# Gated linear attention with a mixture-of-experts block: one query projection moved behind the first scores, and layer-norm steps moved by one slot

### What does this kernel compute?

```python
# attention: B = 16, T = 512, D = 128, H = 8 heads
q = _l2norm((x @ Wq).reshape(Bb, Tt, H, DK))
k = _l2norm((x @ Wk).reshape(Bb, Tt, H, DK))
v = (x @ Wv).reshape(Bb, Tt, H, DV)
alpha = jax.nn.sigmoid(x @ Wg).reshape(Bb, Tt, H, DK)
def step(S, qkva):
    q_t, k_t, v_t, a_t = qkva
    S = a_t[..., None] * S + k_t[..., None] * v_t[:, :, None, :]
    o_t = jnp.einsum('bhkv,bhk->bhv', S, q_t)
    return (S, o_t)
...
x = _layernorm(x + attention(x) @ Wo)
x = _layernorm(x + ffn(x))      # linear, swiglu, mixture of 8 experts (top 4) + shared, linear, swiglu
```

### What does the change do?

In slots 0, 1 and 2 of a batch only the first query projection stays in front of the level-1 scores. The second one now comes between the two groups of transposes of k, as it already does in slot 3, and the first key projection comes behind the second group of transposes. ScalarE takes the second query tile after the first square. The layer-norm variance of the batch before moves from slot 2, level 3, to slot 1, level 5 (in front of `clamp_sums(P + 1, 1)`), GpSimd's power from slot 2 to slot 1, and the application from slot 3 to slot 2, level 3.

```diff
@@ gpsimd body
-                    if p == 2 and not first:
+                    if p == 1 and not first:
                         ln_rstd(b - 1)
@@ tensor body
                     if has_next and p < NP - 1:
-                        for n in range(HP):
-                            project(next_p, P + 1, wq, n)
+                        project(next_p, P + 1, wq, 0)
                     scores(par, P, 1)
...
                             project(next_p, P + 1, wq, 0)
                             transposes_of_k(1 - par, P - 1, 1)
-                            project(next_p, P + 1, wq, 1)
-                        project(next_p, P + 1, wk, 2)
+                        project(next_p, P + 1, wq, 1)
                     if has_prev and not (has_next and p == NP - 1):
                         transposes_of_k(1 - par, P - 1, 1)
                     if has_next:
+                        project(next_p, P + 1, wk, 2)
                         sums_of_squares(P + 1, 0, 0, n_x)
@@ scalar body
                         take_tile(1 - par, P + 1, 0)
-                    if has_next and p < NP - 1:
-                        take_tile(1 - par, P + 1, 1)
                     if has_prev:
                         take_kT(P - 1, 1 if p == NP - 1 else 0)
                     if has_next:
                         square(1 - par, P + 1, 0)
-                        if p == NP - 1:
-                            take_tile(1 - par, P + 1, 1)
+                        take_tile(1 - par, P + 1, 1)
@@ vector body
                         if j == 3 and first and p > 0:
                             low_experts(p - 1)
+                        if j == 5 and p == 1 and not first:
+                            ln_variance(b - 1)
                         if j == 3 and p == 2 and not first:
-                            ln_variance(b - 1)
-                        if j == 3 and p == 3 and not first:
                             ln1_apply(b - 1)
                         if j == 5 and has_next:
                             clamp_sums(P + 1, 1)
```

### What did one profiled run look like?

One profiled execution on the slowest core, in us unless ns is written; L12 is line 12 of the kernel. 1 busy time (PEld: TensorE's weight loads), 2 busy tenths in 40 slices (PEclk: granted clock), 3 DMA queues, 4 the chain that ended last, 5 costly groups with the idle time before them and its releaser, 6 DMA issues.

```text
span 1786.8 us, 83833 instructions
## 1 busy us (share of the span) xinstructions
PE 1677.2 (94%) x36615; PEld 1352.8 (76%) x36615; DVE 1448.2 (81%) x3326; ACT 1110.5 (62%) x2544; POOL 616.8 (35%) x470
## 2 busy tenths in 40 slices
PE   6999999999999999999999999999989999999996
PEld 5777777777877787777787777777877777777774
DVE  4888888878888887778888788878877888888886
ACT  5666656666666666666566666666656665666653
POOL 3322232223322332223232222223325554555544
PEclk9999999999999999999999999999999999999998
DMA  7000000000000000000000000000012222322312
GB/s 219 4 10 10 4 10 4 9 4 10 3 10 10 4 10 4 9 4 10 4 10 10 4 9 4 10 4 10 4 61 83 90 107 71 119 72 107 108 66 66
DMA packets 38139, 60.95 MB, mean 34 GB/s; under 512 B 3080, under 2 KB 24848, under 8 KB 37776
## 3 DMA queue, kind: packets, MB, share of 16 engines
q1 hardware_dynamic: 37776, 55.59, 9.4%
HBM read 46.93 MB, written 4.46 MB: 29 GB/s over the span
## 4 chain that ended last, share of the span: by engine, by line
PE 66%; DVE 16%; issue 9%; ACT 5%; DMA 3%; DVEq 0%; POOL 0%; SPq 0%; POOLq 0%; ACTq 0%
PE bank L548 9%; PE bank L641 7%; PE bank L550 7%; PE bank L549 7%; PE bank L690 7%; PE bank L676 6%; PE bank L587 5%; PE bank L700 4%; PE bank L663 3%; DVE kt_sb L1461 3%; PE bank L598 3%; PE bank L624 3%; PE bank L648 2%; DVE v_sb L1468 2%; DMA ew_raw<-cw_dram 2%
## 5 line engine op out<-in xcount | busy, mean ns | idle before, releaser
L479 POOL TENSOR_TENSOR rn_sb<-ss_sb,expo 128x8 f32<-128x8 f32 x128 | 213.7, 1670 | 746.1 <-DVE ss_sb L1332 746.1
L1287 DVE TENSOR_TENSOR qq_sb<-qq_sb,tot_sb 128x512 f32<-128x512 f32 (+1 forms) x384 | 257.3, 670 | 207.9 <-PE bank L641 159.5
L1287 DVE TENSOR_TENSOR k_sb<-k_sb,tot_sb 128x512 f32<-128x512 f32 (+1 forms) x384 | 331.7, 864 | 1.3 <-PE bank L648 1.3
L1043 ACT ACTIVATE at_sb<-diag_sb 32x256 f32<-32x256 f32 x256 | 106.0, 414 | 164.9 <-DVE diag_sb L1299 160.3
L641 PEld LDWEIGHTS bank<-qq_sb,k_sb 128*32 128x32 f32 x12288 | 126.3, 110 | 70.3 <-issue 59.7
L641 PE MATMUL bank<-qq_sb,k_sb 128*32 128x16 f32 x12288 | 147.6, 186 | 13.2 <-issue 11.6
L323 POOL TENSOR_TENSOR tot_sb<-a_sb 128x512 f32<-128x512 f32 x64 | 96.7, 1511 | 175.8 <-ACT a_sb L1007 165.4
L514 POOL TENSOR_TENSOR wq_lo<-v_sb,wq_hi 128x512 fp32r<-128x512 f32 x80 | 112.8, 1414 | 128.1 <-ACT wq_hi L1096 128.1
L1018 ACT ACTIVATE v_sb<-bank,rn_sb 128x128 f32<-128x128 f32 x512 | 139.5, 384 | 26.3 <-PE bank L550 21.3
L690 PE MATMUL bank<-v_sb,at_sb 128*128 128x128 f32 x1024 | 149.7, 289 | 2.7 <-issue 1.3
L514 POOL TENSOR_TENSOR wk_lo<-v_sb,wk_hi 128x512 fp32r<-128x512 f32 x80 | 112.7, 1412 | 104.3 <-ACT wk_hi L1096 104.3
(11 more groups left out here) (195 smaller groups left out, 4241.5 us busy)
## 6 DMA issues: line engine op xcount, KB each, us to landing
ew_raw<-cw_dram SPq DMA_DIRECT2D x32, 768.0 KB, 6.2
x_nat<-in_L_attn_x_dram SPq DMA_DIRECT2D x16, 256.0 KB, 2.8
x_nat<-x_all SPq DMA_DIRECT2D x16, 256.0 KB, 2.5
ew_raw<-cw_dram SPq DMA_DIRECT2D x16, 256.0 KB, 3.8
e_sb<-cw_dram SPq DMA_DIRECT2D x16, 256.0 KB, 6.9
out_dram<-k_sb SPq DMA_DIRECT2D x16, 256.0 KB, 2.3
ew_raw<-in_L_ffn_exp_w_dram SPq DMA_DIRECT2D x3, 512.0 KB, 5.0
qq_sb<-in_L_attn_Wq_dram SPq DMA_DIRECT2D x1, 512.0 KB, 4.0
```

Of the source, the lines that this page charges most:

```text
L479: nc.gpsimd.tensor_tensor(rn_sb[par][:, i, :, :].rearrange("p h c -> p (h c)"), ss_sb[:, i * G:(i + 1) * G], expo[:, 0:G], ALU.pow).then_i ...
L1287: return nc.vector.tensor_tensor(view, view, by, ALU.mult)
```

### How fast was the old version?

| what | value |
|---|---|
| time, median of 3 runs (lowest, highest) | 1788.54 us (1788.45, 1797.23) |
| profiled execution: its own time, its span | 1788.54 us, 1786.8 us |
| PE busy | 1677.2 us (94%) |
| DVE busy | 1448.2 us (81%) |
| ACT busy | 1110.5 us (62%) |
| POOL busy | 616.8 us (35%) |
| PE on the chain that ended last | 66% |
| DVE on the chain that ended last | 16% |
| granted TensorE clock, mean | 0.992 |

### What happened to the run time?

The edit cost 0.78% of the run time.

The kernel became slower: ratio after to before 1.0078, 95% interval 1.0060 to 1.0095, which is 14 us of 1789.5 us. Single executions of either kernel spread more than usual (before: 1788.5 to 1798.3 us; after: 1801.6 to 1811.1 us), so the ratio comes from more executions than these five of each (30 of the kernel after) and not from their medians. The profiled execution after took 1802.53 us, with a span of 1800.8 us and a mean granted clock of 0.994.

What follows compares the result with a forecast made beforehand. TensorE was taken to set the attention part's pace, busy 94% of the span. Slot 2 +14 us, slots 0 and 1 -12 us, other delays +1.5 us gave +3.5 us: 1792 us, 8 times in 10 between 1775 and 1806 us.

Steps and rivals of the forecast that it cites:

- 0.75 us per batch: Slot 1, level 5 onward: the moved variance delays clamp, growth and then the scores of slot 2 by about 0.75 us.
- The step that failed: Start of slots 0 and 1: first scores win 1.0 us, the projection behind them pays 0.7 us back, net -0.3 us.
- 12 us of gain: Slots 0 and 1, 31 hand-overs: -0.3 us from the projection and -0.1 us from covered waits each, -12 us in all.
- 0.1 us of covered waits: Second transposes of k and first sums of squares: the moved projection covers short waits, about 0.1 us per slot.
- The forecast sum of +3.5 us: Whole kernel: +14 us in slot 2, -12 us in slots 0 and 1, +1.5 us other small delays behind the variance.
- The forecast's sign: Whole kernel: slower by 3.5 us; chances 0.26 faster by over 0.5%, 0.45 within 0.5%, 0.29 slower by over 0.5%.
- +14 us: Slot 2, 15 times: 0.3 us lost by the projection, 0.75 us by the variance, 0.1 us won from covered waits.
- Slot 2 by itself: Start of slot 2: scores move forward 0.35 us, projection costs about 0.7 us, net +0.3 us, less 0.1 us covered waits.
- The strongest way to a faster kernel: Variance finds a hole as everything before it moves forward, all 47 hand-overs gain 0.35 us; time would be 1772 us.

### Why the direction was right and the size too small

**Main cause.** The variance of the layer norm, seven small VectorE instructions and 0.85 us with their waits, was moved into a stretch where VectorE has no idle time and TensorE has only 0.35 us of slack on what comes behind it. Moved by itself, with its power and application left where they were, it made the kernel slower by 0.71% (0.47 to 0.96%); together with them 0.47% (0.22 to 0.72%). The whole change cost 0.78% (0.60 to 0.95%). The query projection moved by itself cost 0.19% (-0.02 to 0.40%), which can't be told from nothing. That the variance is the larger part rests on these executions. The timeline of the whole change splits the loss evenly: per batch 0.5 us at the two stretches behind the variance, and 0.5 us net over the stretches that the projection touches, together some 15 us, against 14 us measured.

**How the variance acts.** The forecast had it delay the clamp (VectorE's small step on the sums of squares), the growth and then the scores of slot 2. The delay is real: 0.6 us for the clamp and for the level-6 growth of k. It reaches TensorE earlier than forecast, at the level-7 scores, whose distance from the level-6 scores grew from 3.72 to 4.13 us in slot 1 and in no other slot. The next level-0 scores lose another 0.1 us. 0.75 us per batch were forecast; at the level-7 and level-0 scores 0.5 us can be seen, because the level-7 scores had 0.35 us of slack. By the stretches that is about 8 us, not 11. The Trainium skill, "TensorE: Matmul & The Clock Gate", section "Architectural detail", says that VectorE takes its instructions strictly in order. The trace agrees: the clamp at 717.27 stood behind the last variance step at 717.19.

**The step that failed.** In the old order two query projections stand in front of a pair's first scores; the change moves the second one behind them. The forecast let the first scores move forward by 1.0 us at the start of slots 0 and 1, against 0.7 us for the projection that comes back behind them, and so booked 12 us of gain. That 1.0 us was read from one hand-over, and without taking off the 0.15 us that at least lie between the end of the growth and the scores, so even there it was 0.9 us. Over 14 batches of the kernel before, VectorE's growth ended 0.51 us ahead of the scores at the start of slot 0 and 0.52 us at that of slot 1, and the scores follow it by 0.15 us at best, so only 0.36 us could be won. With the projection alone moved, the distance between level-0 and level-1 scores shrank by 0.33 to 0.35 us, and the stretch behind the scores grew by 0.70 us. The short waits which the moved projection covers gave 0.18 us back. The net is +0.2 us for each of these slots, where the forecast had 0.3 us of gain and 0.1 us of covered waits, -0.4 us: a loss of some 5 us in the place of a gain of 12 us, by these stretches. The forecast sum of +3.5 us was thus too small mainly because of this one term. The variance, booked 3 us too high, made up for a small part of it. The measured 14 us lay inside the range given, but the range was 31 us wide, and a kernel slower by over 0.5% had been given a chance of 0.29 against 0.45 for one within 0.5%. The forecast's sign was the small rest of +14 us and -12 us, of which the second did not exist, so it owes something to luck.

**Slot 2 by itself** was forecast to lose 0.2 us by the projection. With the projection alone moved it lost 0.4 us, as no wait was saved in its third level; in the whole change it lost 0.3 us. The difference is within what two profiles differ by.

**Why no gain was to be had.** The first scores waited on VectorE's growth in all four slots as soon as only one projection stood in front. With that growth cut short by 0.5 us (most of its second instruction left out), all four starts moved with the new order (level-0 to level-1 scores 1.74 to 1.27 us) and only that of slot 3 with the old one. In the old order the second projection filled a wait that TensorE could not have used otherwise; behind the scores the same matmuls cost their full length of 0.7 us.

**The strongest way to a faster kernel** that the forecast named, that the variance finds a hole because everything before it moves forward, did not happen: in the kernel after, the clamp came 0.96 us behind the start of the level-6 scores, as late as with the variance moved alone (0.98 us).

**What stays open.** The projection and the layer-norm steps measured alone add up to 0.66%, the whole change to 0.78%; that agrees within the intervals. The variance alone measured higher than the three layer-norm steps together, within their intervals as well, and about 5 us of it are not located in the timeline. Executions of the kernel before spread from 1785.6 to 1808.4 us, and stretches far from any change differ by 0.1 to 0.3 us between two profiles, so single terms below that are not settled by one profile. The profile before is of a fast execution (1788.5 us), and those of the parts moved alone lie 9 to 20 us above it.

### What carries over to other kernels?

Before work is moved into a stretch, look at which engine the next consumer waits for there: 0.85 us of small vector instructions cost nothing that could be seen where VectorE waits for TensorE anyway (taking them out of slot 2 did not shorten it), and half of their length where TensorE has 0.35 us of slack on them. Filler in front of a wait is free until the wait ends; moving it behind wins only the time between the release and the old start (0.36 us) and pays its full length (0.7 us). Take such a slack as a mean over many repetitions, not from one: here one hand-over showed 1.05 us where the mean was 0.51 us.

### What did the hardware show?

Growths of k of the same shape took 0.68 us as a rule, but 1.13 us and 1.53 us beside GpSimd's block products. Timeline of the kernel before:

```profile
706.13 1.46 POOL L323 TENSOR_TENSOR tot_sb<-a_sb 128x512 f32<-128x512 f32 x1 [2.61 <-DVE s_sb L1325]
706.60 1.53 DVE L1287 TENSOR_TENSOR k_sb<-k_sb,tot_sb 128x512 f32<-128x512 f32 x1
...
709.00 1.64 POOL L479 TENSOR_TENSOR rn_sb<-ss_sb,expo 128x8 f32<-128x8 f32 x1 [1.42 <-DVE ss_sb L1332]
710.03 0.69 DVE L1287 TENSOR_TENSOR qq_sb<-qq_sb,tot_sb 128x512 f32<-128x512 f32 x1
...
710.60 0.62 POOL L323 TENSOR_TENSOR tot_sb<-tot_sb 128x256 f32<-128x256 f32 x1
710.63 1.13 DVE L1287 TENSOR_TENSOR k_sb<-k_sb,tot_sb 128x512 f32<-128x512 f32 x1
```

Both growths ended 0.54 us after the GpSimd product (708.13 against 707.59, 711.76 against 711.22). The Trainium skill, "SBUF — State Buffer", section "Who interferes with whom", says that a VectorE instruction with two SBUF inputs contends with a GpSimd instruction that reads SBUF; the trace agrees, with 0.45 and 0.85 us added. Not every such pair is slowed: the growth of q at 710.03 took 0.69 us in the midst of a GpSimd power of 1.64 us, which has two SBUF inputs of 8 columns. The longer growth of 1.13 us lies on the very path on which the variance was put, and it was there before and after.
